# Group 0's packed query and key weights are loaded ahead of its rope weights

## The diff under test

Before, group 0's rope weights (256 KB) were issued first and its packed query and key weights (512 KB) behind them. Now the packed weights are issued first; the rope table (192 KB) and group 1's loads follow as before. Nothing else is changed.

```diff
-            load_wq(0)
+            load_wq(0, True)
             sp.dma_start(rope_tab[:, :], rope_k).then_inc(ld_rope, 16)
             load_wq(1, True)
```

## The program it belongs to

```python
mod = (silu(c) @ wmod).reshape(B, 6, 1, -1)
h = layernorm(x) * (1 + ca) + sa
q_c = rmsnorm(h @ w_qa, g_qa)                      # 192 wide
q = (q_c @ w_qb)                                   # 32 heads x (128 nope + 64 rope)
kv = h @ w_kva                                     # 64 latent + 64 rope
k_c = rmsnorm(kv[..., :64], g_kva)
k_nope, v = split(k_c @ w_kvb)                     # per head
q_rope, k_rope = rope(q_rope), rope(kv[..., 64:])
attn = softmax(concat(q_nope, q_rope) @ concat(k_nope, k_rope).T * 192 ** -0.5)
x = x + ga * ((attn @ v) @ w_o)
h = layernorm(x) * (1 + cb) + sb
x = x + gb * (h @ W.T + bias + lora(h))
```

## Where the time went without the edit

| what | value |
|---|---|
| median of 3 runs | 151.16 us (151.04 to 151.37) |
| profiled execution, span from first to last instruction, slowest core (core 4) | 149.1 us |
| spans of the 8 cores | 147.7 to 149.1 us |
| granted TensorE clock, mean of each core | 0.999 to 1.000 of full speed |
| busy share: PE, VectorE, ScalarE, GpSimd | 91%, 81%, 67%, 60% |
| DMA, mean over the span | 183 GB/s |

### Its profile

The page is one execution under the profiler, slowest core; times in us unless marked ns, Lnnn a source line. Parts: engine busy times, 40 slices in busy tenths (PEclk is TensorE's granted clock), DMA queues, the critical chain, the costliest instruction groups (busy, mean ns, idle before and its releaser), DMA issues.

```text
span 149.1 us, 2615 instructions; the slowest of 8 cores (147.7 to 149.1 us)
## 1 busy us (share of the span) xinstructions
PE 135.2 (91%) x833; PEld 114.0 (76%) x833; DVE 121.4 (81%) x268; ACT 100.1 (67%) x230; POOL 89.8 (60%) x94
## 2 busy tenths in 40 slices
PE   0499988999988998999999999999999979999993
PEld 0298877888776676888788877888878858879993
DVE  0489757958999999999997998999999887777612
ACT  3425586977976598696867759786899587751300
POOL 1000079556856687666658756667798899993300
PEclk9999999999999999999999999999999999999999
DMA  4999997498999981474779207935993910000002
GB/s 107 205 288 322 332 339 243 149 228 274 275 313 323 320 296 41 97 253 43 232 202 338 112 8 144 347 134 169 257 348 101 353 49 0 0 2 0 0 4 70
DMA packets 10526, 27.28 MB, mean 183 GB/s; under 512 B 1552, under 2 KB 2320, under 8 KB 9360
## 3 DMA queue, kind: packets, MB, share of 16 engines
q1 hardware_dynamic: 10080, 26.32, 57.8%
q10 hardware_dynamic: 432, 0.79, 2.3%
HBM read 26.84 MB, written 0.26 MB: 182 GB/s over the span
## 4 chain that ended last, share of the span: by engine, by line
PE 38%; DVE 31%; ACT 11%; issue 8%; DMA 7%; SPq 4%; ACTq 0%; DVEq 0%
DMA wm_a<-in_w_mod_a 7%; DVE neg_max L904 6%; PE ps L551 5%; DVE mod_sum L717 4%; DVE pt_lo L883 3%; PE ps L537 3%; PE ps L581 3%; SPq L325 3%; PE ps L687 2%; PE ps L583 2%; PE ps L582 2%; ACT pt_hi L1121 2%; ACT probs L1141 2%; PE ps L521 2%; PE ps L565 2%
## 5 line engine op out<-in xcount | busy, mean ns | idle before, releaser
L1251 POOL TENSOR_TENSOR wo_lo<-wo_in,wo_hi 128x512 fp32r<-128x512 f32 x28 | 37.2, 1332 | 7.6 <-ACT wo_hi L1096 7.6
L1265 POOL TENSOR_TENSOR probs<-probs,row_rec 128x512 f32<-128x512 f32 x25 | 26.5, 1059 | 19.2 <-DVE row_rec L874 18.9
L1141 ACT ACTIVATE probs<-ps,neg_max 128x512 f32<-128x512 f32 x32 | 22.1, 690 | 12.5 <-DVE neg_max L904 12.5
L883 DVE TENSOR_TENSOR pt_lo<-ps,pt_hi 128x512 fp32r<-128x512 f32 x32 | 21.9, 684 | 2.5 <-ACT pt_hi L1121 2.2
L904 DVE TENSOR_REDUCE neg_max<-ps 128x1 f32<-128x512 f32 x32 | 21.6, 676 | 2.5 <-PE ps L527 2.5
L1121 ACT ACTIVATE pt_hi<-ps 128x512 fp32r<-128x512 f32 x32 | 19.2, 599 | 5.9 <-PE ps L537 5.6
L537 PEld LDWEIGHTS ps<-ident,probs 128*128 128x128 f32 x128 | 15.9, 140 | 4.3
L537 PE MATMUL ps<-ident,probs 128*128 128x128 f32 x128 | 19.1, 272 | 0.0
L1096 ACT ACTIVATE wo_hi<-wo_in 128x512 fp32r<-128x512 f32 x28 | 17.8, 634 | 0.2 <-DMA wo_in<-in_wo_pack 0.2
L581 PE MATMUL ps<-wo_hi,v_lo 128*128 128x512 f32 x28 | 12.3, 438 | 2.3 <-issue 1.3
L521 PE MATMUL ps<-kt_hi,q_hi 128*128 128x512 f32 x32 | 14.2, 445 | 0.1
(11 more groups left out here) (170 smaller groups left out, 323.5 us busy)
## 6 DMA issues: line engine op xcount, KB each, us to landing
wo_in<-in_wo_pack SPq DMA_DIRECT2D x7, 1024.0 KB, 8.1
wq_in<-in_wq_pack SPq DMA_DIRECT2D x8, 512.0 KB, 10.8
wm<-in_w_mod SPq DMA_DIRECT2D x16, 256.0 KB, 6.7
wm_a<-in_w_mod_a SPq DMA_DIRECT2D x8, 256.0 KB, 10.1
rope_in<-in_rope_pack SPq DMA_DIRECT2D x8, 256.0 KB, 9.9
wv_in<-in_wv_pack SPq DMA_DIRECT2D x8, 256.0 KB, 4.2
wo_last<-in_wo_pack SPq DMA_DIRECT2D x1, 1024.0 KB, 8.0
w_ffn_sb<-in_w_ffn SPq DMA_DIRECT2D x1, 1024.0 KB, 10.9
```

The costliest lines, as they stand in the source:

```text
L883: v.tensor_tensor(pt_lo[:, g % 2, :, h, :], t_bank[i % 2][:, :].rearrange("p (j q) -> p j q", q=P), pt_hi[:, g % 2, :, h, :].bitcast(fp32) ...
L1141: a.activation(probs[:, i % PROBS, :], s_bank[i % 2][:, :], ACT.Exp, bias=neg_max[:, i % PROBS:i % PROBS + 1], accum_out=row_sum[:, i % PR ...
L1251: gp.tensor_tensor(wo_lo[:, m % WO_RING, :], wo_in[:, m // GH % 2, m % GH, :], wo_hi[:, m % WO_RING, :].bitcast(fp32), ALU.subtract).then_ ...
L1265: gp.tensor_tensor(probs[:, n % PROBS, :], probs[:, n % PROBS, :], row_rec[:, n % PROBS:n % PROBS + 1].broadcast_to((P, S)), ALU.mult).the ...
```

## On the chip

About level: a run takes 0.5% more time than it did.

The changed kernel is slower: 151.66 us (median of 20 runs, 150.94 to 153.21) against 151.18 us (20 runs, 150.76 to 152.87). The medians are 0.3% apart; the ratio over the runs, which leaves out the slowest of the changed kernel, is 1.005, with a 95% interval of 1.0026 to 1.0073.

What follows compares the result with a forecast made beforehand. The bound was the chain from the last modulation weights over VectorE, ScalarE and latent products to VectorE's splits, with GpSimd's rope work beside it inside its slack. The sum was 0 within a few hundredths: 151.2 us, range 150.8 to 151.65 us.

Steps and rivals of the forecast that it cites:

- The slack: GpSimd's rope split for group 0 ends at 21.64 us, the first query product starts at 22.92 us: 1.28 us spare.
- When the rope weights land: Group 0's rope weights, now behind the packed weights, land at 20.55 us, 1.13 us later than the cast's start at 19.42.
- The hand-over: From GpSimd's split end to TensorE's first query product; the prediction gave it no time.
- The forecast's margin of 0.15 us: GpSimd's group 0 work ends at about 22.77 us, 0.15 us ahead of the first query product.
- The rotation of the keys: GpSimd's key rotation slides from ending at 24.23 to about 25.36 us, still ahead of the key turns at 25.71 us.
- The path to a slower end: Rope weights 1.7 us behind, GpSimd ends at 23.3 us, the query product waits 0.4 us, not made up: 151.6 us.
- Any loss of more than 0.2%: Whole kernel slower by over 0.2%: chance 0.26.
- The gain: TensorE's wait for packed weights: none on core 4, 0.2 us saved on core 6, which should not reach the end.

## Afterwards

### Why the prediction was wrong

The main cause: group 0's rope weights arrive too late for GpSimd's split, so TensorE's first query product starts later, by 0.86 us on the mean of the cores in the profiled execution (22.31 to 23.17 us). With the load order left as it was and GpSimd alone made late, the first query product started 1.14 us later and the kernel took 0.9% more. With the new load order and GpSimd's two subtractions left out, that product started at 22.26 us and the kernel took 150.56 and 150.62 us in two runs, beside 150.96 and 151.05 us before the change: the loss was gone. So the late rope weights cost time through GpSimd, which stands between them and TensorE; a further small cost of the new order is not excluded by two runs.

The forecast was 151.2 us, no change, in a range up to 151.65 us; 151.66 us was measured. Step by step:

- *The slack.* It was put at 1.28 us between the end of GpSimd's split and the first query product, and this was right: on the mean of the eight cores of that profile it is 1.34 us.
- *When the rope weights land: the first step that failed.* It was assumed that they would land when the packed weights had landed before, 1.13 us later than before. They landed later than that: at 20.50 us on the mean of the cores, where the packed weights had landed at 19.99 us and the rope weights themselves at 18.70 us. GpSimd's cast started 1.81 us later on the mean of the cores (18.75 to 20.56 us), and 1.58 us later on the core that the forecast was read from. Over four profiles with the new order the mean start lay between 20.06 and 20.65 us, over three with the old one between 18.65 and 18.77 us: a shift of 1.3 to 2.0 us. Why 256 KB behind 512 KB should land later than 512 KB behind 256 KB was not settled; part of it is scatter between executions.
- *The hand-over: the second step that failed, a term that was left out.* The forecast let TensorE start when GpSimd ends. From the end of the split to the first query product there are 0.37 us in the changed kernel's profile (22.80 to 23.17 us). The forecast's margin of 0.15 us would have become a delay of 0.2 us even with the landing right. Put together, on the mean of the cores: 1.83 us of shift in GpSimd's end, less 1.34 us of slack, plus 0.37 us of hand-over, is the 0.86 us. On the core that the forecast was read from, GpSimd ended 0.45 us later than forecast; with the 0.37 us of hand-over and less the margin of 0.15 us, that is the 0.67 us by which the product moved there (22.92 to 23.59 us).
- *The rotation of the keys.* GpSimd's next work was forecast to end at 25.36 us, ahead of TensorE's key turns at 25.71 us. It ended at 25.79 us on that core, and the key turns started at 26.26 us, 2.67 us behind the first query product (2.79 us before) and with no wait for GpSimd. The step held, though only because the query product was late as well; the two paths are nearly equally late.
- *What the wait does to the clock: not foreseen.* Behind its wait for GpSimd, TensorE's granted clock fell to 0.50 on some cores. Of 160 cores in the 20 runs of the changed kernel 18 lost clock, and they took 150.38 us against 148.98 us for the others; in later runs of the kernel before it was 1 of 184 on one chip and 1 of 44 on another. Since the slowest core sets the time, one such core can be enough: the 8 runs without one have a median of 151.39 us, the 12 with one 152.21 us. When TensorE was given dummy products in the wait, none of 32 cores lost clock.
- *The path to a slower end.* It was named: rope weights 1.7 us late, a wait of 0.4 us, 151.6 us. The time came out there and the landing nearly so (1.81 us later on the mean), but the sum was another: it had no hand-over and no fallen clock, and the query product started 0.86 us later on the mean and not 0.4 us. That the time agrees is luck. Any loss of more than 0.2% was given a chance of 0.26.
- *The gain.* The forecast that earlier packed weights bring nothing to the end held: the absorbed products ended at 22.19 us on the mean, 22.21 us before.

How the loss divides between the wait and the clock is known only roughly. When the first query product was held up by 0.72 us of dummy products with the clocks whole, the kernel lost 0.5%, so a late start alone is enough for a loss of this size. When dummy products filled the wait of the changed kernel, its first query product still started 0.38 us behind GpSimd's end, no clock fell, and two runs took 151.57 and 151.59 us, 0.36% above the kernel before. But the runs of the changed kernel without a fallen clock lie only 0.2 us above the median before, and those with one 1.0 us. The Trainium skill's page "TensorE: Matmul & The Clock Gate", in the part on what is actually happening under "Part 1: The HAM clock gate", says that the array's clock is gated by how busy it has been, and names 1.2 and 2.4 GHz as its levels. The trace agrees on the levels, 0.50 and 1.00 of the granted clock, and shows a fall behind a wait of 1.35 us on one core, and none behind one of 1.49 us on another.

### What to carry to other kernels

When two transfers change places, add up the whole path of the one that goes back, not its bytes alone: its landing, the slow engine behind it, and the hand-over to the engine that waits. Slack that is nearly used up on paper will be used up on some core, and the slowest core is the one that is timed. A short wait on a busy TensorE can cost more than its length, as its clock may fall behind it (here about 1.4 us of span on each core hit, 150.38 against 148.98 us); so read the granted clock of each core as well as the wait.

### What the runs showed of the hardware

The hand-over from GpSimd to TensorE took longer than that from VectorE. In the changed kernel the first query product starts 0.36 to 0.37 us behind GpSimd's end on all eight cores (23.22 to 23.59 us on the core shown), while before it started 0.10 us behind VectorE's end on the two cores where it waited for that (22.82 to 22.92 us on one). SyncE, whose next load waits for the same step of GpSimd, issued it 0.09 to 0.10 us behind GpSimd's end (at 23.31 us on the core shown); why TensorE took longer was not tested. A single wait of 1.3 to 1.4 us in the middle of steady products was enough, on some cores, for some 3 us at half clock, about 0.9 us lost by the first scores; and whether the clock fell could not be told from the length of the wait: it held behind waits of 1.44 and 1.49 us on other cores.
